# Layer 1 expert blocks of a decoder: TensorE's program written out, owners loaded singly, weight differences spread, half projections between transposes

## The chip, the core and the metric

The kernel runs on one core of a Trainium2 chip. The metric is the device time of one execution in microseconds. Engines are named as in the profile: PE is TensorE (PEld its weight loads, PEldq instructions that its sequencer handles), DVE is VectorE, ACT is ScalarE, POOL is GpSimd, SP is SyncE.

## What is computed

Two decoder layers over 16 x 128 tokens of 256 channels. Each layer is self attention, cross attention to a context, and a mixture of experts, each on a layer norm and added to the tokens:

```python
x = x + L0_attn(norm(x))            # linear attention
x = x + L0_xattn(norm(x), ctx)      # softmax, 16 heads of 16
x = x + L0_ffn(norm(x))             # 8 experts, 2 per token, gelu
x = x + L1_attn(norm(x))            # causal softmax, 16 heads of 16
x = x + L1_xattn(norm(x), ctx)      # softmax between the heads of a token pair
x = x + L1_ffn(norm(x))             # below

def L1_ffn(x):                      # 32 experts and 8 "zero" experts, 6 per token
    w = top6(softmax(x @ classifier.T) + correction) * 2.5
    out = x * w[:, 32:].sum(-1, keepdims=True)
    for e in range(32):
        gate, up = split(x @ Wgu[e].T)      # 256 -> 2 x 128
        out += w[:, e] * ((silu(gate) * up) @ Wd[e].T)
```

## The kernel before

The program is a row of stages, each a block in which every engine has its own written instruction stream; engines meet only at semaphores. Loops with a register index (`Fori`) run all groups but the last, which is written out behind the loop.

**Softmax attention** (`softmax_attention`, line 352, used for the first layer's cross attention as `xa_` and for the second layer's causal attention as `sa_`). A group is four tiles of 128 tokens in two halves; a step handles one tile with its 16 heads in four score banks. On each step TensorE computes the next step's scores, transposes the four banks of weights `p` (`turn_p`; two PSUM banks take turns, DVE copies three of the four out, ACT the last one), weighs the values, and projects (`output`). Work for the next half is put in between: on the first step of a half the normed rows are transposed (`turn`), ACT copies them (`turned`), TensorE projects keys and queries from them or the context (`keys`, `project`); DVE turns the key products into the masked operand, and only then takes the maximum of the fourth score bank, behind which stand the last exponentials on ACT. On the second step the values are projected. All these projections use the one PSUM bank `mx`.

**Routing** (`dispatch`, line 1779). For each of four groups of 512 tokens DVE computes the picks (`picks`), the rank of every token within its expert (`places`, after TensorE has counted), and sums for the output (`settle`). POOL then scatters the normed rows, 24 indirect transfers of 128 rows a group, to a list sorted by expert in blocks of 128 rows. Beside it the experts' weights, three stage buffers in turn, are split into a bf16 high part (ACT, `w_hi`) and the difference (DVE, `w_lo`), eight experts a group, the differences behind `settle`. SP reloads a buffer when its difference is done.

**Expert blocks** (`silu_blocks`, line 2025). 128 blocks of one expert (its owner) each, worked in 64 pairs, four pairs per loop body on TensorE (`BP`); DVE, ACT, POOL and SP have their whole programs written out. TensorE's work on a pair: transpose the rows (`turn`, 4 transposes), gate and up products (`first`, 12 products: high x high, high x low, low x high for two halves of the channels and two blocks), transpose the hidden rows (`turn_h`, 2), second products (`second`, 6). In one iteration stand `turn(m+3)`, the owners of pair m+2, `first(m+2)`, `second(m)`, `turn_h(m+1)`. The address of a weight depends on the block's owner, which TensorE's sequencer reads from SBUF into a register (`value_load`); `owners` loads two at a time, and a body begins with loading again the owners of its first two pairs, since registers are not carried over the loop's border:

```python
def body(i, last):
    es = {m: owners(i, m) for m in range(2)}
    for m in range(BP):
        if m + 3 < BP or not last:
            turn(i, m + 3)
        if m + 2 < BP or not last:
            es[m + 2] = owners(i, m + 2)
            first(i, m + 2, es[m + 2])
        second(i, m, es[m])
```

ACT splits off the high parts and applies silu, DVE forms the low parts and the product, SP loads rows four pairs ahead and stores results, POOL gathers the results of a group of tokens as soon as its blocks are stored, and DVE adds them, three at most per pair, six pairs later; the last group follows after the last pair.

## Time and profile before

| | |
|---|---|
| median of 3 runs | 1684.61 us (1683.84 to 1689.31) |
| profiled execution | 1686.63 us, span 1684.9 us |
| TensorE busy, weight loads | 1108.3 us (66%), 847.9 us (50%) |
| DVE, ACT, POOL busy | 848.6 (50%), 668.1 (40%), 700.6 us (42%) |
| mean granted clock of TensorE | 0.832 |
| DMA | 159.20 MB, mean 94 GB/s |

The span is the time from the first to the last instruction; the execution's own time holds a little more. A busy share is a mean over stages with different limits, so the stages are read one by one. A row of the timeline gives the start, the duration, engine and line, the written tile and what it was made from, how many instructions of a kind were merged (x4), and in brackets how long the engine had been idle and what released it; "issue" is idle time in which the engine waited for nothing that the profile shows. Rows with two instructions of a kind give the duration as least, median and most in ns, and the first and the last start.

### The profile page before, as it was taken

The page shows a single profiled execution, that of the slowest core. Times are in us where ns is not written, and L with a number is a line of the kernel's source. Part 1 is how long each engine was busy: PE and PEld are TensorE (multiplying, and loading weights), DVE is VectorE, ACT ScalarE, POOL GpSimd, SP SyncE. Part 2 cuts the span into 40 slices and gives each one's busy share as a digit, 9 for nine tenths or more (in the row PEclk, how much of TensorE's full clock was granted, in tenths as well). Part 3 has the DMA queues.
Part 4 walks back from the last instruction along what each step waited for, and adds up shares of the span by engine and source line. Part 5 has one row for each costly group of instructions (what it writes and reads, how often), then busy time and mean ns, then how long its engine had stood idle before and what let it go on. Part 6 is the DMA issues. An engine that isn't in the chain of part 4 may idle for free. (4 is left out here: it accounts for less than half of the span.)

```text
span 1684.9 us, 29453 instructions
## 1 busy us (share of the span) xinstructions
PE 1108.3 (66%) x8711; PEld 847.9 (50%) x8712; DVE 848.6 (50%) x2060; ACT 668.1 (40%) x2342; POOL 700.6 (42%) x837
## 2 busy tenths in 40 slices
PE   4785888652999999288884688751110467777650
PEld 2553666541888888156652466531110355555530
DVE  2544666551565555268864465437665122344542
ACT  1222767410444555156661576622221233333320
POOL 2774455325881000366644344314666100055244
PEclk9898999755999999789998799875555688888885
DMA  8224333003341110300004365323443233365433
GB/s 272 75 83 136 113 112 113 1 25 118 116 142 56 47 41 32 99 26 25 25 1 92 56 117 109 56 53 114 150 144 120 85 107 112 105 181 165 143 116 99
DMA packets 129741, 159.20 MB, mean 94 GB/s; under 512 B 13648, under 2 KB 106126, under 8 KB 129664
## 3 DMA queue, kind: packets, MB, share of 16 engines
q1 hardware_dynamic: 114816, 119.68, 25.0%
q0 software_dynamic: 14848, 38.59, 7.2%
q8 instruction: 36, 0.59, 0.1%
q14 instruction: 41, 0.34, 0.1%
HBM read 88.72 MB, written 72.88 MB: 96 GB/s over the span
## 5 line engine op out<-in xcount | busy, mean ns | idle before, releaser
L2098 POOL DMA_INDIRECT se_got<-back,m_place x96 | 97.2, 1012 | 248.0 <-DMA back<-se_yr 202.7
L1855 POOL DMA_INDIRECT sent<-rt_n_xn,m_place x96 | 101.2, 1054 | 61.1 <-DVE m_place L1930 33.1
L1059 ACT ACTIVATE ha_p<-ha_sc,ha_nm 128x128 f32<-128x128 f32 x256 | 92.0, 410 | 68.6 <-PE ha_tp L1157 49.1
L608 ACT ACTIVATE sa_p<-sa_sc,sa_nm 128x128 f32<-128x128 f32 x256 | 91.4, 394 | 64.9 <-DVE sa_nm L489 36.9
L918 POOL TENSOR_TENSOR ha_p<-ha_p,ha_rz 128x512 f32<-128x512 f32 x64 | 65.3, 1041 | 114.3 <-DVE ha_rz L953 114.3
L608 ACT ACTIVATE xa_p<-xa_sc,xa_nm 128x128 f32<-128x128 f32 x256 | 91.5, 395 | 47.4 <-PE xa_tp L692 33.4
L1643 DVE TENSOR_TENSOR gb_hb<-gb_ph,sp_b 128x512 f32<-128x512 f32 x92 | 63.6, 692 | 90.9 <-PE gb_ph L1727 89.0
L2200 PE MATMUL se_pg<-m_wh,se_xh 128*128 x256 | 80.4, 314 | 42.1 <-issue 26.7
L445 POOL DMA_INDIRECT sa_got<-back_rows,place x32 | 33.0, 1030 | 179.3 <-POOLq L32 170.5
L2190 PE MATMUL se_px<-ident,se_xr 128*128 128x128 f32 x256 | 46.3, 313 | 89.1 <-issue 45.5
L1727 PE MATMUL gb_ph<-gb_xh,sp_wh 128*128 128x256 bf16 x368 | 101.4, 276 | 0.7 <-issue 0.7
L1727 PE MATMUL gb_ph<-gb_xh,sp_wl 128*128 128x256 bf16 x368 | 101.3, 275 | 0.0
L1727 PE MATMUL gb_ph<-gb_xl,sp_wh 128*128 128x256 bf16 x368 | 101.3, 275 | 0.0
L2164 ACT ACTIVATE se_yr<-se_py 128x512 f32<-128x512 f32 x64 | 38.2, 597 | 153.8 <-PE se_py L2217 153.8
L436 POOL TENSOR_TENSOR xa_p<-xa_p,xa_rz 128x512 f32<-128x512 f32 x64 | 65.1, 1044 | 72.9 <-DVE xa_rz L493 72.9
L2110 DVE TENSOR_TENSOR se_hf<-se_sg,se_pg 128x256 f32<-128x256 f32 x64 | 26.9, 421 | 134.6 <-ACT se_sg L2154 134.5
L436 POOL TENSOR_TENSOR sa_p<-sa_p,sa_rz 128x512 f32<-128x512 f32 x64 | 67.1, 1071 | 57.5 <-DVE sa_rz L493 57.4
L1677 ACT ACTIVATE gb_hf<-gb_hb 128x512 f32<-128x512 f32 x92 | 57.8, 629 | 75.5 <-DVE gb_hb L1643 75.5
L2106 DVE TENSOR_TENSOR se_xl<-se_px,se_xh 128x512 bf16<-128x512 f32 x64 | 44.3, 692 | 77.0 <-ACT se_xh L2148 76.6
L2190 PEld LDWEIGHTS se_px<-ident,se_xr 128*128 128x128 f32 x256 | 35.0, 161 | 93.1 <-issue 93.0
L2200 PE MATMUL se_pg<-m_wh,se_xl 128*128 x256 | 80.1, 313 | 0.0
L2200 PE MATMUL se_pg<-m_wl,se_xh 128*128 x256 | 80.1, 313 | 0.0
(397 smaller groups left out, 3449.2 us busy)
## 6 DMA issues: line engine op xcount, KB each, us to landing
sent<-sp_zero SPq DMA_DIRECT2D x8, 2048.0 KB, 7.9
se_xr<-sent SPq DMA_DIRECT2D x64, 256.0 KB, 2.9
back<-se_yr SPq DMA_DIRECT2D x64, 256.0 KB, 3.2
rt_stage<-in_L_ffn_w SPq DMA_DIRECT2D x32, 384.0 KB, 4.3
sp_stage<-in_L_ffn_w SPq DMA_DIRECT2D x32, 256.0 KB, 2.6
sp_stage<-in_L_ffn_w POOLq DMA_DIRECT2D x32, 256.0 KB, 3.0
sent_rows<-sp_zero SPq DMA_DIRECT2D x1, 5888.0 KB, 19.2
gb_xr<-sent_rows SPq DMA_DIRECT2D x23, 256.0 KB, 2.8
```

What stands on the lines that cost most here:

```text
L436: pool.tensor_tensor(p[:, b], p[:, b], rz[:, b, :].unsqueeze(2).to_broadcast([P, 4, P]), ALU.mult).then_inc(S["scaled"], 1)
L608: op = act.activation(p[:, b, j, :], sc[b][:, j, :], ACT.Exp, bias=nm[:, b, j:j + 1], accum_out=z[:, b, j:j + 1])
L918: pool.tensor_tensor(p[:, b], p[:, b], rz[:, b, :].unsqueeze(2).to_broadcast([P, 4, P]), ALU.mult).then_inc(S["scaled"], 1)
L1059: op = act.activation(p[:, b, j, :], sc[b][:, j, :], ACT.Exp, bias=nm[:, b, j:j + 1], accum_out=z[:, b, j:j + 1])
L1643: dve.tensor_tensor(hb[:, u % 2], ph[u % 4][:], b1, ALU.add).then_inc(S["biased"], 1)
L1677: act.activation(hf[:, u % 2], hb[:, u % 2], ACT.Gelu_apprx_tanh)
L1727: op = pe.matmul(ph[u % 4][:, j, :], W[w][:, bass.ds(e * 2, 1), at:at + P].rearrange("p a n -> p (a n)"), x[:, m % 4, kc, :], start=(n == ...
L1855: pool.indirect_dma_start(out=M["sent"], out_offset=bass.IndirectOffsetOnAxis(ap=M["place"][:, g * TG + t, c:c + 1], axis=0), in_=Bs[g % 2 ...
L2098: pool.indirect_dma_start(out=got[:, t, c, :], out_offset=None, in_=M["back"][0:2 * done[g] * P, :], in_offset=bass.IndirectOffsetOnAxis(a ...
L2106: dve.tensor_tensor(xl[:, m % 2], px[m % 2][:], xh[:, m % 2], ALU.subtract).then_inc(S["xlo"], 1)
L2190: op = pe.transpose(px[m % 2][:, c, a, :], xr[:, m % NX, a, c * P:(c + 1) * P], K["ident"][:])
L2200: op = pe.matmul(pg[m % 2][:, a, :], x[:, m % 2, kc, a, :], part(w, es[a], kc * C), start=(n == 0), stop=(n == 3 * KC - 1))
```

## The change

In `softmax_attention` ACT copies the transposed normed rows before the first exponentials of the step instead of behind them. On TensorE the key products of the next half, and on second steps the first half of the value products, are cut in halves; one half comes between the second and the third bank's transposes of `p`, the other after the fourth. In `dispatch` DVE forms the first three differences of a group between picks and places, from the second group on. In `silu_blocks` the loop of TensorE becomes straight code over 64 pairs: waits against constants, each owner loaded once, from a constant address, one after the first block's six products of a pair and one after the second block's, for the pair after it.

```diff
@@ ACT, softmax_attention
             def body(i, last):
                 for t, h, first, follows, more, ahead in steps(last):
+                    if first and more:
+                        turned(i, h + 1)
                     for b in range(U):
                         if follows:
                             exponentials(i, t + 1, b)
-                        if b == 0 and first and more:
-                            turned(i, h + 1)
@@ TensorE, softmax_attention
-            def project(what, src, full):
-                for c in range(KC):
+            def project(what, src, full, halves=range(KC)):
+                for c in halves:
...
-                op.then_inc(full, 1)
+                if KC - 1 in halves:
+                    op.then_inc(full, 1)
...
-            def turn_p(i, t):
-                for b in range(U):
+            def turn_p(i, t, units):
+                for b in units:
                     pe.wait_ge(S["scaled"], i * UG + U * t + b + 1)
...
-                    turn_p(i, t)
+                    turn_p(i, t, (0, 1))
                     if first and more:
                         pe.wait_ge(S["mx_act"], i * 4 + 2 * h + 3)
-                        keys(i, h + 1)
+                        keys(i, h + 1, (0,))
                     if not first and more:
-                        values(0)
+                        values(0, (0,))
+                    turn_p(i, t, (2, 3))
+                    if first and more:
+                        keys(i, h + 1, (1,))
+                    if not first and more:
+                        values(0, (1,))
                     weigh(i, t)
@@ DVE, dispatch (AHEAD = 3)
+            def low_weights(es):
+                for e in es:
+                    dve.wait_ge(M["s"]["w_hi"], e + 1)
+                    dve.tensor_tensor(M["wl"][:, e, :], stage[:, e % 3, :], M["wh"][:, e, :], ALU.subtract).then_inc(M["s"]["w_lo"], 1)
...
                 picks(g)
+                if g:
+                    low_weights(split_of(g)[:AHEAD])
                 places(g)
                 settle(g)
-                for e in split_of(g):
-                    dve.wait_ge(M["s"]["w_hi"], e + 1)
-                    dve.tensor_tensor(M["wl"][:, e, :], stage[:, e % 3, :], M["wh"][:, e, :], ALU.subtract).then_inc(M["s"]["w_lo"], 1)
+                low_weights(split_of(g)[AHEAD if g else 0:])
@@ TensorE, silu_blocks
-            def owners(i, m):
-                return [pe.value_load(M["owner"][0:1, bass.ds((i * BP + m) * 2 + a, 1)], min_val=0, max_val=NR1 - 1) for a in range(2)]
+            es = {}
+
+            def owner(b):
+                if b < NB1:
+                    es[b] = pe.value_load(M["owner"][0:1, b:b + 1], min_val=0, max_val=NR1 - 1)
...
-            def first(i, m, es):
-                pe.wait_ge(S["xlo"], i * BP + m + 3)
-                pe.wait_ge(S["prod"], i * BP + m + 1)
+            def first(m):
+                pe.wait_ge(S["xlo"], m + 3)
+                pe.wait_ge(S["prod"], m + 1)
                 for a in range(2):
                     n = 0
                     for kc in range(KC):
                         for x, w in ((xh, "wh"), (xh, "wl"), (xl, "wh")):
-                            op = pe.matmul(pg[m % 2][:, a, :], x[:, m % 2, kc, a, :], part(w, es[a], kc * C),
+                            op = pe.matmul(pg[m % 2][:, a, :], x[:, m % 2, kc, a, :], part(w, es[2 * m + a], kc * C),
                                            start=(n == 0), stop=(n == 3 * KC - 1))
                             n += 1
+                    if a == 0:
+                        owner(2 * m + 2)
                 op.then_inc(S["gu"], 1)
+                owner(2 * m + 3)
...
             pe.wait_ge(M["s"]["w_lo"], NR1)
-            turn(0, 0)
-            turn(0, 1)
-            first(0, 0, owners(0, 0))
-            turn(0, 2)
-            first(0, 1, owners(0, 1))
-            turn_h(0, 0)
-            bodies(pe, body)
+            owner(0)
+            owner(1)
+            turn(0)
+            turn(1)
+            first(0)
+            turn(2)
+            first(1)
+            turn_h(0)
+            for m in range(NP):
+                if m + 3 < NP:
+                    turn(m + 3)
+                if m + 2 < NP:
+                    first(m + 2)
+                second(m)
+                if m + 1 < NP:
+                    turn_h(m + 1)
```

## Rows read from the trace of the kernel before

**Rows 1.** Table of stretches: start:end, us, busy (instructions) per engine, clock, DMA share, GB/s.

```profile
1389.69:1409.20 19.51, 14.07 (x96) 11.35 (x97) 5.79 (x12) 6.77 (x16) 0.00 (x0) 0.83 0.34 108
1485.26:1504.78 19.52, 14.06 (x97) 11.31 (x97) 8.53 (x18) 6.77 (x16) 13.70 (x14) 0.83 0.66 191
165.00:312.00 147.00, 121.61 (x1188) 89.28 (x1186) 96.64 (x217) 105.71 (x530) 72.49 (x82) 1.00 0.29 97
```

**Rows 2.** Timeline of TensorE in the expert blocks: first body, inside one, last body.

```profile
1332.27 0.89 PE L2190 MATMUL se_px<-ident,se_xr 128*128 128x128 f32 x4 [2.92 <-issue]
...
1400.41 0.28 PE L2200 MATMUL se_pg<-m_wh,se_xh 128*128 x1 [0.62 <-issue]
...
1619.04 0.90 PE L2190 MATMUL se_px<-ident,se_xr 128*128 128x128 f32 x4 [2.40 <-issue]
```

**Rows 3.** Chain that ended last, two runs of twelve first products: start, us, what.

```profile
1391.54 2.74 PE se_pg L2200 x12
...
1403.96 1.48 PE se_pg L2200 x12
```

**Rows 4.** Rows of TensorE's sequencer: owner loads (whole stage, loop, tail), then second products' waits.

```profile
L2180 PEldq TENSOR_LOAD <-m_owner x192: 294/299/937, 1320.7 to 1623.0; - x192
...
L2180 PEldq TENSOR_LOAD <-m_owner x2: 298/298/298, 1402.2 to 1403.0; - x2
...
L2180 PEldq TENSOR_LOAD <-m_owner x2: 296/298/300, 1622.3 to 1623.0; - x2
...
L2214 PEldq EVENT_SEMAPHORE  x2: 51/51/51, 1401.3 to 1404.8; - x2
...
L2214 PEldq EVENT_SEMAPHORE  x2: 51/51/51, 1621.5 to 1624.8; - x2
```

**Rows 5.** Timeline of one pair: transposes of hidden rows, and their low part.

```profile
1398.97 0.38 PE L2209 MATMUL se_ph<-ident,se_hf 128*128 128x128 f32 x2
...
1400.48 0.42 DVE L2114 TENSOR_TENSOR se_hl<-se_ph,se_hh 128x256 bf16<-128x256 f32 x1
```

**Rows 6.** Timeline of POOL: a gather of results, and the pause before it.

```profile
1636.60 1.00 POOL L2098 DMA_INDIRECT se_got<-back,m_place  x1 [0.30 <-issue]
```

**Rows 7.** Page, part 3: an instruction queue, packets, MB, share of 16 engines.

```profile
q8 instruction: 36, 0.59, 0.1%
```

**Rows 8.** Timeline of the routing stage's second group: places, differences, first scatter on POOL.

```profile
1187.84 0.18 DVE L1900 TENSOR_SCALAR rt_cap<-rt_nb 128x32 f32<-128x32 f32 x1
...
1201.77 2.69 DVE L1975 TENSOR_TENSOR m_wl<-rt_stage,m_wh 128x768 bf16<-128x768 f32 x3
...
1215.46 0.96 DVE L1975 TENSOR_TENSOR m_wl<-rt_stage,m_wh 128x768 bf16<-128x768 f32 x1 [2.27 <-ACT m_wh L1990]
...
1196.09 1.04 POOL L1855 DMA_INDIRECT sent<-rt_n_xn,m_place  x1 [5.58 <-DVE m_place L1930]
```

**Rows 9.** Timeline of a first step in xa, its context load (DMA issues), and sa's like.

```profile
202.50 0.38 SPq L428 DMA_DIRECT2D xa_cT<-in_ctx_T  x1
...
xa_cT<-in_ctx_T SPq DMA_DIRECT2D x8, 256.0 KB, 2.9
...
204.24 0.66 PE L650 MATMUL xa_mx<-ident,xa_n_xn 128*128 128x128 f32 x4
...
205.37 0.37 ACT L608 ACTIVATE xa_p<-xa_sc,xa_nm 128x128 f32<-128x128 f32 x1 [2.26 <-PE xa_tp L692]
...
206.76 0.61 ACT L594 ACTIVATE xa_xnT<-xa_mx 128x512 f32<-128x512 f32 x1
...
207.80 1.89 PE L656 MATMUL xa_mx<-xa_cT,w_L_xattn_Wk 128*128 128x256 f32 x8
...
209.73 1.41 DVE L499 SCALAR_TENSOR_TENSOR xa_kk<-xa_mx,w_L_xattn_bk,evenodd 128x512 f32<-128x512 f32 x2 [1.28 <-PE xa_mx L656]
...
211.77 0.37 ACT L608 ACTIVATE xa_p<-xa_sc,xa_nm 128x128 f32<-128x128 f32 x1 [1.12 <-DVE xa_nm L489]
...
841.67 1.41 DVE L499 SCALAR_TENSOR_TENSOR sa_kk<-sa_mx,w_L_attn_bk,evenodd 128x512 f32<-128x512 f32 x2 [1.29 <-PE sa_mx L656]
```

More of the change, by code:

```diff
@@ L657, in project, with keys, values @@
                                        start=(kc == 0), stop=(kc == KC - 1))
-                op.then_inc(full, 1)
-            def keys(i, h):
-                if ctx_dram is not None:
+                if KC - 1 in halves:
+                    op.then_inc(full, 1)
+            def keys(i, h, halves=range(KC)):
+                if ctx_dram is not None and 0 in halves:
                     pe.wait_ge(S["ctx_in"], i * 32 + h * 16 + 16)
-                project("wk", cT, S["k_full"])
-            def values(t):
-                for kc in range(KC):
+                project("wk", cT, S["k_full"], halves)
+            def values(t, halves=range(KC)):
+                for kc in halves:
                     op = pe.matmul(mx2[:, t], cT[:, kc, t * P:(t + 1) * P], W["wv"][:, kc, :], start=(kc == 0), stop=(kc == KC - 1))
@@ L1785, in dispatch @@
     ROWS = NB1 * P
+    AHEAD = 3
     with ExitStack() as ctx:
@@ L2029, in silu_blocks @@
     NP = NB1 // 2
-    BP = 4
     I = I1
@@ L2057, in silu_blocks @@
         block = ctx.enter_context(nc.Block())
-        def bodies(eng, body):
-            with eng.Fori(0, NP // BP - 1) as i:
-                body(i, False)
-            body(NP // BP - 1, True)
         def two(rows_of_pair):
@@ L2178, in _, with turn @@
         def _(pe):
-            def owners(i, m):
-                return [pe.value_load(M["owner"][0:1, bass.ds((i * BP + m) * 2 + a, 1)], min_val=0, max_val=NR1 - 1) for a in range(2)]
             def part(w, e, at):
                 return M[w][:, bass.ds(e, 1), at:at + C].rearrange("p a n -> p (a n)")
-            def turn(i, m):
-                pe.wait_ge(rows[m % NX], (i + m // NX) * 16 + 16)
-                pe.wait_ge(S["xlo"], i * BP + m + 1)
+            es = {}
+            def owner(b):
+                if b < NB1:
+                    es[b] = pe.value_load(M["owner"][0:1, b:b + 1], min_val=0, max_val=NR1 - 1)
+            def turn(m):
+                pe.wait_ge(rows[m % NX], m // NX * 16 + 16)
+                pe.wait_ge(S["xlo"], m + 1)
                 for c in range(KC):
@@ L2199, in first, with turn_h @@
                         for x, w in ((xh, "wh"), (xh, "wl"), (xl, "wh")):
-                            op = pe.matmul(pg[m % 2][:, a, :], x[:, m % 2, kc, a, :], part(w, es[a], kc * C),
+                            op = pe.matmul(pg[m % 2][:, a, :], x[:, m % 2, kc, a, :], part(w, es[2 * m + a], kc * C),
                                            start=(n == 0), stop=(n == 3 * KC - 1))
                             n += 1
+                    if a == 0:
+                        owner(2 * m + 2)
                 op.then_inc(S["gu"], 1)
-            def turn_h(i, m):
-                pe.wait_ge(S["prod"], i * BP + m + 3)
-                pe.wait_ge(S["lo"], i * BP + m + 1)
+                owner(2 * m + 3)
+            def turn_h(m):
+                pe.wait_ge(S["prod"], m + 3)
+                pe.wait_ge(S["lo"], m + 1)
                 for a in range(2):
@@ L2210, in turn_h, with second @@
                 op.then_inc(S["h_turned"], 1)
-            def second(i, m, es):
-                pe.wait_ge(S["lo"], i * BP + m + 3)
-                pe.wait_ge(S["y_out"], i * BP + m + 1)
+            def second(m):
+                pe.wait_ge(S["lo"], m + 3)
+                pe.wait_ge(S["y_out"], m + 1)
                 for a in range(2):
                     for n, (h, w) in enumerate(((hh, "wh"), (hh, "wl"), (hl, "wh"))):
-                        op = pe.matmul(py[m % 2][:, a, :], h[:, m % 2, a, :], part(w, es[a], KC * C), start=(n == 0), stop=(n == 2))
+                        op = pe.matmul(py[m % 2][:, a, :], h[:, m % 2, a, :], part(w, es[2 * m + a], KC * C), start=(n == 0), stop=(n == 2))
                 op.then_inc(S["used"], 1)
-            def body(i, last):
-                es = {m: owners(i, m) for m in range(2)}
-                for m in range(BP):
-                    if m + 3 < BP or not last:
-                        turn(i, m + 3)
-                    if m + 2 < BP or not last:
-                        es[m + 2] = owners(i, m + 2)
-                        first(i, m + 2, es[m + 2])
-                    second(i, m, es[m])
-                    if m + 1 < BP or not last:
-                        turn_h(i, m + 1)
-            pe.wait_ge(M["s"]["w_lo"], NR1)
-            turn(0, 0)
-            turn(0, 1)
-            first(0, 0, owners(0, 0))
-            turn(0, 2)
-            first(0, 1, owners(0, 1))
-            turn_h(0, 0)
-            bodies(pe, body)
+            pe.wait_ge(M["s"]["w_lo"], NR1)
+            owner(0)
[14 more added lines that the diff above has]
+                    turn_h(m + 1)
 NE0, TOP0, H0 = 8, 2, 1024
```

## The prediction, made before the change was run

> **What bounds the kernel now.** I read the table of stretches first, then TensorE's timeline, the chain of waits and the rows of TensorE's sequencer. The stretch that the change rewrites is the loop over the layer 1 blocks. Four pairs take 19.5 us there, of which TensorE is busy 14.1, DVE 5.8 and ACT 6.8; in a stretch with gathers DVE reaches 8.5 and POOL 13.7 [rows 1]. So no engine is full, and TensorE's granted clock is 0.83. The timeline says why: before the first transpose of every loop body TensorE is idle for 2.9 us and waits for nothing that the profile shows; before a first product inside a body it is 0.62 us [rows 2]. From 1332.27 to 1619.04 lie 15 bodies, 60 pairs, so 4.78 us a pair [rows 2]. The chain shows a second cost: twelve products take 2.74 us after such a gap and 1.48 us elsewhere [rows 3], about 0.21 and 0.11 us apiece (less the last one's own tail). That is the half and the full clock. A pair is 12 + 6 products and 4 + 2 transposes; at the full clock's pitch its array work is 24 x 0.11 = 2.64 us, at the half clock's 24 x 0.213 = 5.1 us.
>
> The rows of the sequencer name the gap: TENSOR_LOAD, 192 of them at a median of 299 ns [rows 4]. Sixteen bodies load twelve owners each, two pairs of them twice. The load itself isn't the whole price: inside the loop two loads start 0.75 us apart, in the straight tail of the program, with a constant address, 0.65 us [rows 4], since register operations and an assertion follow each. The sequencer handles these in line, and no product is issued meanwhile. The waits of two consecutive second products start 3.5 us apart in the loop and 3.3 us apart in the straight tail [rows 4], both more than 2.64. **Inside a body the sequencer is the bound, and at its border the four extra loads.**
>
> **The blocks written out.** In steady state a pair still issues two loads, so placing them singly takes no sequencer time away: it only spreads the gap. What goes is the border of the body: four loads, the branch, and the half clock that follows. The new period comes from the straight tail. Its 3.3 us hold two loads (1.3), twelve products, six products and two transposes, but no transposes of rows; their issue lies between nothing and the 4 x 0.11 us that they take on the array. I take **3.35 us**. The upper end is 3.5, the loop's own, which holds everything and dearer loads; the lower is 3.2, that less twice the 0.1 that a load saves, and less 0.1 for waits against constants.
> 60 pairs: 60 x (4.78 - 3.35) = 85.8 us less. Ahead of them the first border goes, 2.9 us [rows 2]. The first four owners are hidden already by other waits. After them the last body loads one pair of owners less, 1.3 us. Together **90.0 us** less.
>
> Does another engine then bind? ACT needs 6.8 / 4 = 1.7 us a pair and DVE 8.5 / 4 = 2.1 where gathers are summed [rows 1], 2.9 if it sums three a pair as its program allows. The tightest dependence is from the transposes of the hidden rows, 1398.97, to the difference that ends at 1400.90 [rows 5]: 1.9 us, then the second products. Between them the sequencer issues twelve products and two loads: 1.3 us, two thirds of the 2.0 that a pair takes without loads, and 1.3, together 2.6. So some 0.7 us of slack remains. Transfers: the share of 0.34 without gathers becomes 0.34 x 19.5 / 13.4 = 0.49; the gathers' own 0.66 - 0.34 = 0.32 on top makes 0.81 [rows 1]. The gathers of one group are 24 x 1.30 = 31 us on POOL [rows 6], and a group's twelve pairs will last 40 us where they last 57 now. So the six pairs that DVE waits before it sums still suffice (20 us against about 15 until the first tile's six have landed). After the last product 24 gathers remain as now: the tail is unchanged.
>
> **The clock.** It fell only behind idle stretches like the 2.9 us at the border. The written-out program has gaps of about 0.6 us at the loads, as the inside of a body has now, where the clock holds. A stretch of 147 us in the first cross attention, with TensorE busy for 121.6, was granted 1.00 throughout [rows 1]. I take the full clock in the sum and price its loss below.
>
> **Straight code must be fetched.** Over the whole span the larger instruction queue moved 36 blocks, 0.59 MB [rows 7]. No row shows what a program sixteen bodies long adds to that. I cost it at nothing, because the straight tail ran its 3.3 us a pair with no gap of its own; the other end is a stall per former body as long as a border's, 15 x 2.9 = 44 us. A gain is excluded, since the border's gap is counted already. The Trainium skill, "Runtime: NRT & Kernel Launch", section "Instruction fetch mechanics", says that a program streams in 16 KiB blocks and that crossing one is mostly hidden; 0.59 MB in 36 blocks agrees. The Trainium skill, "DMA: Bandwidth & Descriptors", section "Latency and other measured facts", puts a floor of about 600 ns on a tensor_load, which speaks against the change: by it two loads would make the pair about 0.6 us longer than my sum, 1614 us in all. The row has 299 ns [rows 4], so the row stands.
>
> **The weight differences.** In the routing stage DVE's chain paces POOL: POOL waits 5.6 us for the places of each later group [rows 8]. Three of eight differences move ahead of the places. They lie bare there: the first operation of the places has no idle time before it that could cover 2.7 us [rows 8]. What comes back is the tail of the group: the eight now run from 1201.77 to 1216.42, 14.65 us, mostly waiting for the next weights, because a stage buffer is reloaded only after its difference. With three done early, SP reloads those buffers during the places. Then three differences run at once (2.7) and two stand behind a reload, at most 2.3 + 0.96 each [rows 8]: 9.2 us at the longest. Groups 1 and 2 each give back 14.65 - 9.2 - 2.7 = 2.75 or more, the last group only pays 2.7 before its places, and POOL's last 24 scatters set the end: 2 x 2.75 - 2.7 = 2.8 us less at least. If the two reloads overlap, as their issue allows, one wait of 2.3 goes in each group, and it is 7.4. I take **4 us**; ends 0 and 7. The differences of the last group stay behind its scatters.
>
> **The attention stages.** On the first step of each half ACT is idle 2.26 us before its exponentials, which wait for the transposed products, while the normed rows (204.24 + 0.66) could be copied [rows 9]. Now it copies them at 206.76, so the key products wait until 207.80 and end at 209.7; DVE stands idle 1.28 us for them, and the last exponentials behind DVE 1.12 us [rows 9]. After the change the copy runs from about 205.0 to 205.6, half of the key products (0.95 us of 1.89) fills TensorE's wait for DVE's copy, and the rest ends about 0.95 us sooner. The next score waits for the queries, which follow those exponentials, so the step is shorter by that. I take 0.9 us; it can't exceed the 1.28, and 0.4 if the second half stands behind the transposes. Both stages have seven such steps, and the causal stage shows 1.29 at the same place [rows 9]: 14 x 0.9 = **12.6 us** less, ends 6 and 16. A new wait comes with it: the first half of the keys now stands ahead of two transposes in TensorE's queue, behind the context. That is issued at 202.50 and lands after 2.9 us, 205.4 [rows 9], just before 205.6; late context would hold those transposes, and with them DVE's copy and ACT. For the half values in the other steps I count nothing: the weighing waits there for ACT's copy.
>
> **Sum.** 90.0 + 4 + 12.6 = 106.6 us. The profiled execution took 1686.6 us (span 1684.9), 2.0 above the median of 1684.6. The gains come off the median: **1578 us**; a profiled execution would be near 1580.
>
> **Rivals.**
> Loads hidden, 9%: the sequencer works ahead of the array, so queued products cover the loads and the array's 2.64 binds, say 2.75: 60 x 0.6 = 36 us more, 1542. For it: the loads are spread. Against it: 3.3 us in the straight tail, where the array had work queued. The Trainium skill, "TensorE: Matmul & The Clock Gate", table at its start, gives TensorE a queue of 64 instructions, which is what this rival would draw on.
> The clock still falls, 14%: the gaps of 0.6 us suffice, and a quarter of the stretch runs at the half clock, as now (5.1 us of 19). A pair then averages 1 / (0.74 / 3.35 + 0.26 / 5.1) = 3.68 us, 20 us more: 1598; half of the stretch, 4.04 us and 1619. Against it: inside a body such gaps leave twelve products at 1.48 us [rows 3].
> Fetches uncovered, 5%: up to 44 us, 1578 to 1622. For it speaks only that the stage has run no straight program of that length so far.
> Slower, 3%: each single load drains the array. If the sequencer may read its register only when the products before it are done, 0.65 us and a restart of about 0.2 stand bare twice a pair, and with the clock down to half a pair is 5.1 + 1.7 = 6.8 us: 60 x 2.0 = 121 us more than now, less 20 elsewhere, 1786. It ends above the time before once a pair exceeds 4.78 + 20 / 60 = 5.1 us. For it: the longest loads take 937 ns. Against it: the median is 299 with products queued [rows 4].
> The change does less than it says, 5%: the compiler keeps the loop's address work and a pair stays at 3.5 or above, and the attention steps give nothing: 1600.
>
> **How the numbers follow.** The forecast has 64%: its terms' ends give 3.2 and 3.5 us a pair (-9, +9), 7 and 0 (-3, +4), 16 and 6 (-3, +7), so 1563 to 1598. To hold 8 in 10 the range takes in part of the hidden loads and the milder clock cases: 1550 to 1605. A change within 0.3%, about 5 us, can't be told from none here. Faster 0.96, same 0.01, slower 0.03: all cases but the draining loads, and a remnant of mixed ones, stay well below 1679.
>
> **What would show it.** 128 TENSOR_LOADs instead of 192, starting 0.65 us apart from what follows; no idle of 2.9 us in the stage; a granted clock of 1.00 there; second products 3.35 us apart; places of the last group about 4 us sooner against the start of the routing; DVE's wait for key products down from 1.3 to about 0.3 us. Wrong would be: a pair at 2.7 us (loads were hidden), half-clock rows between the loads, or attention steps of unchanged length.

## The result, and the profile after

The changed kernel takes **1574.43 us** (median of 4, 1570.9 to 1580.72) where the kernel before, beside it on the same chip, takes 1685.36 (1683.84 to 1689.31): ratio **0.934** [0.931, 0.938]. The forecast was 1578 us, its range 1550 to 1605. The profiled execution of the changed kernel has a span of 1579.0 us, that of before 1684.9.

The stages, cut at the first and the last instruction that writes a stage's own tiles (the routing ends with the first load of block rows, the blocks with the last eviction of their results), in us:

| stage | before | after | difference | forecast |
|---|---|---|---|---|
| start to first cross attention | 137.66 | 137.57 | -0.1 | 0 |
| first cross attention | 184.14 | 176.79 | -7.35 | -6.3 |
| routing of layer 0 and its blocks | 354.60 | 353.55 | -1.0 | 0 |
| causal attention (with the 4.67 ahead of it) | 218.00 | 215.06 | -2.94 | -6.3 |
| second cross attention | 236.44 | 236.87 | +0.4 | 0 |
| routing of layer 1 | 185.86 | 181.00 | -4.86 | -4 |
| expert blocks of layer 1 | 315.62 | 225.18 | -90.44 | -90.0 |
| last gathers and sums | 52.63 | 53.00 | +0.4 | 0 |
| span | 1684.9 | 1579.0 | -105.9 | -106.6 |

The bulk came from where it was forecast. First two stretches of the written-out blocks, four pairs long, without and with gathers (start:end, us, busy per engine, clock, DMA share, GB/s); they answer to the first two of [rows 1]:

```profile
1339.00:1352.40 13.40, 11.72 (x101) 9.32 (x100) 5.79 (x12) 6.65 (x17) 0.00 (x0) 1.00 0.54 167
1460.00:1473.40 13.40, 11.63 (x98) 9.01 (x96) 8.73 (x19) 6.56 (x16) 10.36 (x11) 1.00 0.82 243
```

Nearly the same busy times of DVE and ACT as in [rows 1] now lie in 13.4 us instead of 19.5; the granted clock is 1.00, the upper of its two levels (2.4 GHz; 0.50 is 1.2), and the DMA shares of 0.54 and 0.82 stand beside the 0.49 and 0.81 that were forecast. TensorE's timeline, the fourth pair's rows, one pair, and the last pair's rows:

```profile
1312.64 0.60 PE L2198 MATMUL se_px<-ident,se_xr 128*128 128x128 f32 x4
...
1474.79 0.60 PE L2198 MATMUL se_px<-ident,se_xr 128*128 128x128 f32 x4
1477.20 0.28 PE L2228 MATMUL se_py<-m_wh,se_hh 128*128 x1 [0.46 <-issue]
1477.86 0.38 PE L2220 MATMUL se_ph<-ident,se_hf 128*128 128x128 f32 x2
1478.08 0.60 PE L2198 MATMUL se_px<-ident,se_xr 128*128 128x128 f32 x4
...
1513.37 0.60 PE L2198 MATMUL se_px<-ident,se_xr 128*128 128x128 f32 x4
```

From 1312.64 to 1513.37 lie 60 pairs: **3.35 us** a pair, where [rows 2] give 4.78. The 2.9 us ahead of a body are gone; one idle stretch a pair is left, 0.46 us ahead of the second products, with nothing that the profile shows to wait for. The table of waits says the same of the whole stretch, TensorE before and then after (us in total, times, longest):

```profile
PE se_px L2190 <- issue: 43.1, 15, 2.9
PE se_pg L2200 <- issue: 26.1, 30, 1.2
PE se_pg L2200 <- DVE se_hf L2110: 14.7, 15, 1.1
```

```profile
PE se_py L2228 <- issue: 27.9, 60, 1.0
PE se_py L2228 <- DVE se_hl L2119: 2.0, 2, 1.7
```

The sequencer's rows, of the whole stage and of two loads near 1479 (least, median and most in ns; first and last start), and the page's line on the larger instruction queue (blocks, MB, share of 16 engines):

```profile
L2191 PEldq TENSOR_LOAD <-m_owner x128: 295/302/854, 1300.9 to 1514.9; - x128
...
L2191 PEldq TENSOR_LOAD <-m_owner x2: 838/841/844, 1478.4 to 1480.2; - x2
```

```profile
q8 instruction: 51, 0.84, 0.2%
```

There are 128 loads for 192 [rows 4], and 51 instruction blocks for 36 [rows 7]. The slowest pair of the stage, 4.37 us from 1478.08, is the one with the two loads of 0.84 us.

### The profile page after: what moved, and what is told of

It reads as the page before. It is cut to its first block and busy times, and to the rows that moved or that the text cites. A ratio compares the mean times of both kernels' runs of the same rounds, so it can differ in the third digit from the quotient of the medians.

```text
span 1579.0 us, 28960 instructions
## 1 busy us (share of the span) xinstructions
PE 1076.1 (68%) x8711; PEld 818.0 (52%) x8712; DVE 850.8 (54%) x2060; ACT 666.0 (42%) x2342; POOL 704.7 (45%) x837
## 5 line engine op out<-in xcount | busy, mean ns | idle before, releaser
L1653 DVE TENSOR_TENSOR gb_hl<-gb_hf,gb_hh 128x512 bf16<-128x512 f32 x92 | 73.1, 794 | 0.6 <-ACT gb_hh L1685 0.6
L2208 PE MATMUL se_pg<-m_wh,se_xh 128*128 x256 | 70.6, 276 | 1.3 <-DVE se_xl L2111 0.7
L1747 PE MATMUL gb_py<-sp_wh,gb_hh 128*128 x368 | 70.3, 273 | 0.3 <-DVE gb_hl L1653 0.3
L1747 PE MATMUL gb_py<-sp_wl,gb_hh 128*128 x368 | 70.2, 273 | 0.0
L1747 PE MATMUL gb_py<-sp_wh,gb_hl 128*128 x368 | 70.2, 273 | 0.0
L2208 PE MATMUL se_pg<-m_wh,se_xl 128*128 x256 | 70.1, 274 | 0.0
```

Source lines behind the costliest of these rows:

```text
L1653: dve.tensor_tensor(hl[:, u % 4], hf[:, u % 2], hh[:, u % 4], ALU.subtract).then_inc(S["lo"], 1)
L1747: op = pe.matmul(py[m % 2][:, a * C:(a + 1) * C], h[:, u % 4, j, a * P:(a + 1) * P], W[w][:, bass.ds(e * 2 + 1, 1), at:at + C].rearrange(" ...
L2208: op = pe.matmul(pg[m % 2][:, a, :], x[:, m % 2, kc, a, :], part(w, es[2 * m + a], kc * C), start=(n == 0), stop=(n == 3 * KC - 1))
```

## The experiments

Theory at this point: TensorE's sequencer is the bound of a pair, with 2.0 us for its products and 0.65 for each of two loads; the three parts of the change add up. Rivals: the place of the loads is what helps; their time is hidden by queued products; the attention gain hangs on one edit alone. The names in the table are those of the experiments below. What they gave, from their traces (us; the blocks' pair is the mean of 60, from the fourth pair's transposes to the last pair's):

| kernel | first cross attn. | causal attn. | routing | blocks | a pair | ratio to before |
|---|---|---|---|---|---|---|
| before | 184.1 | 213.3 | 185.9 | 315.6 | 4.78 | 1 |
| changed | 176.8 | 210.4 | 181.0 | 225.2 | 3.35 | 0.934 [0.931, 0.938] |
| together | 175.8 | 207.7 | 179.1 | 224.5 | 3.33 | 0.935 [0.933, 0.936] |
| twice | 176.3 | 207.2 | 180.5 | 326.8 | 4.97 | 0.994 [0.992, 0.996] |
| no_assert | 175.8 | 207.6 | 180.5 | 196.5 | 2.87 | 0.919 [0.918, 0.921] |
| four_at_once | 176.1 | 208.3 | 179.8 | 194.7 | 2.84 | 0.916 [0.915, 0.918] |
| later_sums | 176.2 | 210.4 | 180.5 | 189.1 | 2.76 | 0.915 [0.914, 0.917] |
| blocks_only | 182.1 | 213.5 | 184.5 | 224.6 | 3.32 | 0.949 [0.947, 0.951] |
| dispatch_only | 181.5 | 212.5 | 179.7 | 318.3 | 4.81 | 0.996 [0.994, 0.998] |
| att_only | 176.1 | 206.1 | 185.4 | 316.3 | 4.79 | 0.993 [0.990, 0.995] |
| att_turned | 182.3 | 212.8 | 185.9 | 315.7 | 4.79 | 1.001 [0.999, 1.002] |
| att_halves | 187.4 | 219.9 | 185.6 | 317.2 | 4.78 | 1.005 [1.003, 1.007] |
| whole_values | 176.3 | 205.3 | 180.2 | 224.4 | 3.32 | 0.935 [0.933, 0.937] |
| best | 176.2 | 208.8 | 174.7 | 190.8 | 2.78 | 0.910 [0.908, 0.912] |

### Does it matter where the loads stand?

```diff
-                    if a == 0:
-                        owner(2 * m + 2)
                 op.then_inc(S["gu"], 1)
-                owner(2 * m + 3)
...
                 if m + 2 < NP:
+                    owner(2 * m + 4)
+                    owner(2 * m + 5)
                     first(m + 2)
```

> The changed kernel, but both owners of a pair are loaded together ahead of its first products, as before the change; the program stays written out. Theory (the sequencer's issue bounds a pair and the place of a load is no matter): a pair stays at 3.35 us, the whole within 5 us of the changed kernel's 1574, the ratio to before 0.932 to 0.938. Rival (loading singly is what keeps the array fed and the clock up): the gap of 1.3 us in one piece costs 0.15 us or more a pair, a lower clock in part of the stage, 1584 us or more.

Measured: 3.33 us a pair, 0.935. The place is no matter; what the change brought in the blocks is the loop's border. What the border was made of stands in the rows of the sequencer of before, at the border of 1348 us, the branch and then the loads up to the first transpose at 1351.78:

```profile
L2061 PEldq COMPARE_BRANCH  x1: 208/208/208, 1348.2 to 1348.2; - x1
...
L2180 PEldq TENSOR_LOAD <-m_owner x4: 297/300/306, 1348.6 to 1350.9; - x4
```

The branch with its register operations takes 0.4 us, the four repeated loads with theirs 3.0. A body of four pairs went from 19.12 to 13.38 us. By subtraction, as an estimate, 3.4 of these 5.7 us are the border's instructions, 0.6 the cheaper issue inside a body (four times 3.5 [rows 4] against 3.35), and the last 1.7 about what one pair at the half clock costs, 5.1 us in place of 3.5. By this, half of the gain is loads that are no longer repeated, and little of it the branch.

With both loads together only the row of the gap changes, from the second products to the first ones (PE se_pg <- issue: 30.2 us, 58 times, longest 0.7), and the clock stays at full.

### What does a load cost?

```diff
                     es[b] = pe.value_load(M["owner"][0:1, b:b + 1], min_val=0, max_val=NR1 - 1)
+                    es[b, 1] = pe.value_load(M["owner"][0:1, b:b + 1], min_val=0, max_val=NR1 - 1)
```

> The changed kernel, but every owner is loaded twice, the second time into a register that nothing reads: 256 TENSOR_LOADs. Theory (nothing hides a load): 2 x 0.65 us more a pair, 4.65 us, 60 x 1.3 = 78 us more, 1652 us at the full clock. Rival (queued products cover part of a load): less, down to 3.35 us and 1574 if all is covered. Second rival (gaps of 1.3 us let the clock fall): half-clock stretches between the loads and up to 5.5 us a pair, 1700 us.

Measured: 4.97 us a pair, 0.994. Nothing hides a load; the rival of the queue falls. The pair is 0.3 longer than the theory's 4.65. The sequencer's rows of the repeated kernel tell why:

```profile
L2191 PEldq TENSOR_LOAD <-m_owner x81: 297/308/1074, 1399.3 to 1599.7; - x81
...
L2192 PEldq TENSOR_LOAD <-m_owner x80: 294/302/927, 1400.6 to 1598.6; - x80
```

The medians are those of single loads, but 50 of the 256 loads took over 0.4 us, most near 0.7, all at the last two load places of a pair; with some 0.4 us each they make 20 us, the missing 0.3 a pair. The four pairs of this stage without a long load, at the full clock throughout, took 4.63 to 4.71 us, the theory's 4.65. In the changed kernel 8 of 128 are that long, in the kernel before 11 of 192. What makes a load long isn't settled. The clock was 0.96 and 0.92 in two stretches of this stage (1320 to 1400 and 1400 to 1600), with TensorE idle for 1.4 us on average, 1.9 at most, before the second products: the half clock shows again, but in small part; pairs with one long load that ran at the full clock took mostly 4.9 to 5.3 us, so the missing 0.3 is there without it.

The other direction, loads without the test of their bounds:

```diff
-                if b < NB1:
-                    es[b] = pe.value_load(M["owner"][0:1, b:b + 1], min_val=0, max_val=NR1 - 1)
+                if b < NB1 and b % 1 == 0:
+                    _, v = nc.values_load_multi_w_load_instructions(M["owner"][0:1, b:b + 1], engines=(mybir.EngineType.PE,), min_val=0, max_val=NR1 - 1, skip_runtime_bounds_check_because="DVE caps the owners")
+                    es.update({b + j: v[j] for j in range(1)})
```

> The changed kernel, but the 128 loads go without the test of their bounds: a TENSOR_LOAD stays, the register operation and the assertion behind it go. Theory (sequencer time of any kind counts): about 0.29 of the 0.65 us of each load goes, a pair falls from 3.35 to 2.77 us, 60 x 0.58 = 35 us less than the changed kernel, 1540 us. Rival (the load's own read is what the products wait for, and the register operations lie beside it): 3.35 us and 1574 stay. Second rival (other engines bind from about 3 us on: DVE's sums, the gathers, the chain over the hidden rows): 2.9 to 3.1 us a pair, 1548 to 1560.

Measured: a median pair of 2.75 us, a mean of 2.87, 0.919: 28.7 us less in the blocks. Of the 0.65 us of a load in the changed kernel, by the start times of the sequencer's rows, 0.36 go to the load, 0.21 to the register operation and 0.08 to the assertion; twice the last two is 0.58 a pair, and the median pair fell by 0.56 (3.31 to 2.75). So the sequencer's time counts whatever it is spent on. Then the load itself, four owners at a time:

```diff
-                if b < NB1:
-                    es[b] = pe.value_load(M["owner"][0:1, b:b + 1], min_val=0, max_val=NR1 - 1)
+                if b < NB1 and b % 4 == 0:
+                    _, v = nc.values_load_multi_w_load_instructions(M["owner"][0:1, b:b + 4], ...)
+                    es.update({b + j: v[j] for j in range(4)})
```

> As no_assert, but one load reads four owners into four registers, every second pair: 32 TENSOR_LOADs. Theory: with 0.3 to 0.6 us for such a load the sequencer needs 2.0 + 0.15 to 0.35 us a pair and the array's 2.64 us bounds: 2.65 to 2.75 us a pair, 1535 us. If four owners cost four reads (1.2 us a load): 2.65 to 2.8 us all the same, with a gap at every second pair. Rival (DVE, the gathers or the chain over the hidden rows bind before the array): 2.9 to 3.1 us a pair, 1548 to 1560, with waits for DVE in place of the idle issue.

```profile
L2191 PEldq TENSOR_LOAD <-m_owner x32: 327/332/607, 1297.7 to 1477.6; - x32
```

Four owners in one load take 332 ns, one takes 302. The Trainium skill, "Runtime: NRT & Kernel Launch", section "Instruction fetch mechanics", puts a TENSOR_LOAD at about 200 ns a register even for bulk. An estimate by that figure is 0.8 us for four registers; this load, from SBUF, took 0.33.

Measured: a median pair of 2.73 us, a mean of 2.84. In a stretch without gathers TensorE was busy all the time, and its only waits from 1310 to 1475 are four for DVE:

```profile
1310.00:1390.00 80.00, 80.00 (x709) 68.80 (x707) 42.43 (x89) 48.19 (x118) 0.00 (x0) 1.00 0.61 189
```

```profile
PE se_py L2229 <- DVE se_hl L2119: 6.4, 4, 2.4
```

No idle issue is left. At that point the array bounds, as the theory has it (24 x 0.11 = 2.64), but four slow pairs remain, of 3.8 to 5.2 us, one with each of these waits. DVE's waits from 1300 to 1485 in this kernel say for what:

```profile
DVE se_hf L2115 <- ACT se_sg L2159: 54.4, 43, 1.5
...
DVE xs L2127 <- DMA se_got<-back,m_place: 6.1, 4, 2.3
```

DVE stood at the sum of a gather that had not landed, and TensorE's second products behind it. The prediction's remark that six pairs suffice held at 3.35 us a pair (no such wait in the changed kernel) and no longer at 2.73.

```diff
-                ready = sum(m >= d + 6 for d in done) * TG * TOP1
+                ready = sum(m >= d + 8 for d in done) * TG * TOP1
```

> As four_at_once, but DVE begins a group's sums eight pairs behind the group's last block where it was six. Theory (four pairs of 3.8 to 5.2 us there had DVE at a gather that had not landed, 6.1 us together): those waits go, a mean pair falls from 2.84 to 2.75 us, 6 us less than four_at_once's 1546: 1540. Rival (the wait only moves, since DVE has the same sums to do and the gathers keep their pace): 1546.

```profile
DVE xs L2127 <- DMA se_got<-back,m_place: 1.7, 1, 1.7
```

Measured: one such wait of 1.7 us is left, the pair is 2.76 and the blocks 5.5 us shorter than in four_at_once. The whole doesn't show it (0.915 beside 0.916, inside both intervals): in the profiled execution the other stages together took 4.5 us longer, 2.1 of them in the causal attention, for a reason that comes below. So the gain is shown for the stage alone, in one execution.

### Do the parts add up?

Each of the three alone on the kernel before; the edits are those of the change. First the blocks:

```diff
-            bodies(pe, body)
+            for m in range(NP):
+                if m + 3 < NP:
+                    turn(m + 3)
...
```

> The kernel before with the written-out blocks alone. Theory (the parts add up, the blocks hold the bulk): from the first row load to the last eviction 225 us as in the changed kernel, 90 us less than before; the whole 1595 us, ratio 0.944 to 0.948. Rival (part of the gain in the stage comes from weight differences that are ready earlier): 230 us or more in the stage, 1600 us or more.

Measured: blocks 224.6 us, 0.949, 1598 us. The stage gains the same 91 us without the earlier differences. The ratio lies just outside the expected 0.944 to 0.948, by less than its own interval.

```diff
+                if g:
+                    low_weights(split_of(g)[:AHEAD])
                 places(g)
...
```

> The kernel before with the three early differences alone. Theory: places of groups 1, 2, 3 at +2, -2, -5.5 us against before, the row loads 4.5 to 5 us sooner, all of it kept to the end: 0.9970 to 0.9974. Rival (the blocks stage absorbs it, since its beginning waits for something else): 0.999 to 1.0.

Measured: the routing 179.7 us, 5 to 6 less than in the kernels without the edit (184.5 to 185.9), 0.996 [0.994, 0.998]. It is kept to the end: the interval leaves out the rival's 0.999. (In the profiled execution the blocks took 318.3 us, 2.7 longer than in before, with the same code there.)

Then both attention edits, ACT's and TensorE's, whose diffs stand in the next section:

> The kernel before with the edits of the attention stages alone. Theory: 0.85 us less for two steps in steady state, first cross attention 7 us shorter, causal attention 5 to 6 us shorter when its first scores don't meet the half clock: 12 to 13 us less, ratio 0.9925 to 0.9932. Rival (the 2.94 us of the causal stage in the changed kernel are what the edit gives there, its longer beginning belongs to the edit): 10 us less, 0.994, and the first scores again at 1.9 us for four mask products.

Measured: the first cross attention 176.1, the causal attention 206.1, 0.993. Here the causal stage gains 6 to 7 us, not the 2.94 of the changed kernel's profile. (The second cross attention, which no edit touches, took 240.3 us in this execution, and 236.4 to 237.3 in the profiles of all other kernels; why isn't known.) The three ratios' gains, 0.051 + 0.004 + 0.007 = 0.062, stand beside the whole's 0.066: the parts add up within their intervals.

### Which attention edit carries the gain?

```diff
+                    if first and more:
+                        turned(i, h + 1)
                     for b in range(U):
...
-                        if b == 0 and first and more:
-                            turned(i, h + 1)
```

> The kernel before with ACT's earlier copy of the transposed rows alone; the key products stay whole behind the transposes. Theory (in the trace of before the key products start right when the last transposes end, 207.31 + 0.49 = 207.80, so they wait for their place in the queue and not for the copy, which ended at 207.37): within 2 us of before, ratio 0.999 to 1.001. Rival (the prediction's reading, the copy holds the keys): most of the 12 us, 0.993 to 0.995.

The timeline of a first step with ACT's copy moved and the key products whole, TensorE's products, ACT's copy and DVE's masked operand; it answers to [rows 9]:

```profile
205.17 0.66 PE L650 MATMUL xa_mx<-ident,xa_n_xn 128*128 128x128 f32 x4
...
205.86 0.60 ACT L594 ACTIVATE xa_xnT<-xa_mx 128x512 f32<-128x512 f32 x1 [1.82 <-PE xa_mx L650]
...
208.24 0.66 PE L692 MATMUL xa_tp<-ident,xa_p 128*128 128x128 f32 x4 [0.54 <-DVE xa_pT L515]
...
208.74 1.89 PE L656 MATMUL xa_mx<-xa_cT,w_L_xattn_Wk 128*128 128x256 f32 x8
...
210.67 0.75 DVE L499 SCALAR_TENSOR_TENSOR xa_kk<-xa_mx,w_L_xattn_bk,evenodd 128x512 f32<-128x512 f32 x1 [1.28 <-PE xa_mx L656]
```

The copy comes 1.8 us sooner against the first transposes (0.69 us behind them here, 2.52 in [rows 9]), and the keys don't: 3.57 us behind them here, 3.56 in [rows 9]. DVE waits the same 1.28 us. Measured 1.001, every step as long as before. The copy did not hold the keys.

```diff
-                    turn_p(i, t)
+                    turn_p(i, t, (0, 1))
...
-                        keys(i, h + 1)
+                        keys(i, h + 1, (0,))
...
+                    turn_p(i, t, (2, 3))
+                    if first and more:
+                        keys(i, h + 1, (1,))
```

> The kernel before with the halved key and value products alone; ACT copies the transposed rows at its old place, behind the first four exponentials. Theory (neither edit works alone): the first half of the keys needs the bank that the copy frees, in the trace of before at 207.37, and holds the third bank's transposes from 206.12 to about 208.6; less the half that no longer follows behind the transposes, a first step is 1.0 to 1.7 us longer, 14 to 24 us in all, ratio 1.008 to 1.014. Rival (the halves carry the gain and the place of the copy is no matter): 0.992 to 0.994.

```profile
207.07 0.66 PE L650 MATMUL xa_mx<-ident,xa_n_xn 128*128 128x128 f32 x4
...
209.59 0.60 ACT L594 ACTIVATE xa_xnT<-xa_mx 128x512 f32<-128x512 f32 x1
...
210.32 1.13 PE L656 MATMUL xa_mx<-xa_cT,w_L_xattn_Wk 128*128 128x256 f32 x4 [1.72 <-ACT xa_xnT L594]
...
211.29 1.04 PE L693 MATMUL xa_tp<-ident,xa_p 128*128 128x128 f32 x8
...
213.23 1.41 DVE L499 SCALAR_TENSOR_TENSOR xa_kk<-xa_mx,w_L_xattn_bk,evenodd 128x512 f32<-128x512 f32 x2 [0.61 <-PE xa_mx L656]
```

Now the copy does hold them: the first half waits 1.72 us for it and the transposes stand behind. Measured 1.005: slower, but by about 8 us and not 14 to 24; two steps of the first cross attention take 20.9 us where 20.2 were. The expectation had left out that the last two banks' transposes, once late, run in one piece (x8), since DVE has emptied both buffers meanwhile. So neither edit gains alone; the copy is the halves' condition.

```diff
-                    if not first and more:
-                        values(0, (0,))
                     turn_p(i, t, (2, 3))
...
-                        values(0, (1,))
+                        values(0)
```

> The changed kernel, but the value products of the second steps stand whole behind the transposes, as before. Theory (the weighing waits for ACT's copy there, so the halves of the values bring nothing): within 2 us of the changed kernel, two steps of the first cross attention stay at 19.4 us, of the causal attention at 21.1. Rival (the halved values carry the 0.66 us by which the second steps became shorter, 9.45 to 8.79): 20.0 and 21.7 us, 1580 to 1584 us.

Measured: two steps take 19.34 us (19.38 in the changed kernel) in the first, 21.05 (21.07) in the causal attention; 0.935. The halved values bring nothing.

### A faster version

```diff
-                if g:
-                    low_weights(split_of(g)[:AHEAD])
+                ahead = AHEAD if g < NG - 1 else 0
+                low_weights(split_of(g)[:ahead])
                 places(g)
                 settle(g)
-                low_weights(split_of(g)[AHEAD if g else 0:])
+                low_weights(split_of(g)[ahead:])
```

> As later_sums, and the three early differences stand in the first three groups and not in the last. Theory (a group pays some 2 us for them once and gives 6 back at the next group's places; the last group only pays): places of the last group 6 us sooner than in the changed kernel, of which POOL, with 33.7 us of scatters a group, keeps 4 to 6: 1535 us, ratio 0.909 to 0.912. Rival (POOL's scatters bind at once and the early differences hold back its first group): places come sooner, the row loads don't, 1540.

First scatters of the four groups on POOL with what they waited for: the first and the last two of the kernel before (the second is in [rows 8]), all of the changed kernel, all of this one:

```profile
1156.18 1.09 POOL L1855 DMA_INDIRECT sent<-rt_n_xn,m_place  x1 [14.91 <-DVE m_place L1930]
...
1235.88 1.04 POOL L1855 DMA_INDIRECT sent<-rt_n_xn,m_place  x1 [5.59 <-DVE m_place L1930]
1275.27 0.99 POOL L1855 DMA_INDIRECT sent<-rt_n_xn,m_place  x1 [6.97 <-DVE m_place L1930]
```

```profile
1145.20 1.09 POOL L1862 DMA_INDIRECT sent<-rt_n_xn,m_place  x1 [14.91 <-DVE m_place L1937]
1187.17 1.05 POOL L1862 DMA_INDIRECT sent<-rt_n_xn,m_place  x1 [6.90 <-DVE m_place L1937]
1222.98 1.04 POOL L1862 DMA_INDIRECT sent<-rt_n_xn,m_place  x1 [1.66 <-DVE m_place L1937]
1258.65 0.99 POOL L1862 DMA_INDIRECT sent<-rt_n_xn,m_place  x1 [2.03 <-DVE m_place L1937]
```

```profile
1147.37 1.09 POOL L1862 DMA_INDIRECT sent<-rt_n_xn,m_place  x1 [17.34 <-DVE m_place L1937]
1183.03 1.04 POOL L1862 DMA_INDIRECT sent<-rt_n_xn,m_place  x1 [1.94 <-DVE m_place L1937]
1218.81 1.04 POOL L1862 DMA_INDIRECT sent<-rt_n_xn,m_place  x1 [1.94 <-DVE m_place L1937]
1252.11 0.97 POOL L1862 DMA_INDIRECT sent<-rt_n_xn,m_place  x1 [0.80 <-DVE m_place L1937]
```

From the first to the last group's start it is 119.1 us before (1156.18 to 1275.27), 113.5 in the changed kernel, 104.7 here, 2.4 of which come back at the later first start. POOL's wait is down to 0.8 to 1.9 us a group: its own scatters are next. The routing takes 174.7 us, 6.3 less than in the changed kernel. Measured: **1537.7 us, 0.910** [0.908, 0.912], faster than both kernels.

## Why the prediction was right, point by point

**The bound and the blocks: right, and for its reason.** The forecast -90.0 came out as -90.44. Its terms: 60 pairs by 4.78 - 3.35, forecast 85.8, measured 86.0; ahead of the fourth pair's transposes 2.9, measured 3.8 (15.6 us from the first row load before, 11.8 after); behind the last pair's 1.3, measured 0.6. The pair of 3.35 was read off the straight tail [rows 4], which already ran the program that the change makes of the whole stage, but for the transposes of rows; the tail's 3.3 and the median pair of 3.31 agree. That the sequencer bounds was argued then and is shown now: the pair follows the sequencer's instructions up (twice) and down (no_assert) nearly one for one, until the array binds at 2.73 (four_at_once). That spreading the loads brings nothing itself is shown by together.

**Loads hidden: fell.** Queued products can't cover the loads in the mean, since the sequencer needs 2.0 + 2 x 0.65 of the pair's 3.35 us whatever the order; where the loads stand only decides where the gap shows (together).

**The clock: as forecast.** It is 1.00 in both stretches of the stage shown above; gaps of 0.4 to 0.5 us do not lower it.

**Fetches: no cost found.** 15 more instruction blocks went through the larger queue, and 60 straight pairs ran at 3.35 us with no idle stretch over 1.0 us but those behind a late product of DVE. "Loads that drain the array" and "does less than it says" fall by the same rows.

**The price of a load.** The Trainium skill, "DMA: Bandwidth & Descriptors", section "Latency and other measured facts", has about 600 ns. The trace has 302 ns for the instruction and about 650 with the register operation and the assertion that follow it, which no_assert takes away. The sum by rows was right.

**The weight differences: right in kind, a little small.** Forecast -4 (0 to 7), measured -4.9 and, alone, 5 to 6. Between the starts of the groups on POOL before, 39.9, 39.8 and 39.4 us, and after, 42.0, 35.8 and 35.7: the first early differences cost 2.1 (forecast 2.7), and two groups gain 4.0 and 3.7 net (forecast 2.75 or more).

**The attention: size nearly right, reason wrong.** Forecast -12.6; the two stages gave -7.35 and -2.94 in the profiles. In undisturbed steps two took 20.23 and then 19.38 us in the first cross attention, 21.92 and 21.07 in the causal one: 0.85 a first step for the 0.9 forecast, and DVE's wait for the key products fell from 1.28 to 0.42. The changed kernel's timeline of a first step:

```profile
202.45 0.66 PE L650 MATMUL xa_mx<-ident,xa_n_xn 128*128 128x128 f32 x4
...
203.15 0.60 ACT L594 ACTIVATE xa_xnT<-xa_mx 128x512 f32<-128x512 f32 x1 [1.82 <-PE xa_mx L650]
...
203.87 1.13 PE L656 MATMUL xa_mx<-xa_cT,w_L_xattn_Wk 128*128 128x256 f32 x4
...
206.02 1.03 PE L656 MATMUL xa_mx<-xa_cT,w_L_xattn_Wk 128*128 128x256 f32 x4
...
207.09 1.41 DVE L499 SCALAR_TENSOR_TENSOR xa_kk<-xa_mx,w_L_xattn_bk,evenodd 128x512 f32<-128x512 f32 x2 [0.42 <-PE xa_mx L656]
```

From the first transposes to DVE's operand it is 4.64 us, 5.49 in [rows 9]. The failed step is the sentence that ACT copies the rows at 206.76, "so the key products wait until 207.80". They waited there for the last transposes, in the trace of before:

```profile
207.31 0.66 PE L692 MATMUL xa_tp<-ident,xa_p 128*128 128x128 f32 x4 [0.54 <-DVE xa_pT L515]
```

Four transposes keep the next ones 0.49 us behind them in the same step (204.24 to 204.73), and 207.31 + 0.49 is 207.80; the copy had ended at 207.37. att_turned confirms it: with the copy early and nothing else, the keys start no sooner. The gain is that half of the keys fills TensorE's wait for DVE's copy of `p`, which the prediction named second; the early copy only makes that possible. The new wait that it priced, late context, was not seen in any step of the profiled execution.

The 7.35 of the first cross attention is in part luck: in the profiles of the kernels without either edit or with ACT's alone that stage took 181.5 to 182.3 us, and 184.1 in before, whose last two steps took 17.96 us and 15.9 in those; with both edits it took 175.8 to 176.8. That is about 6 us, a little under the forecast's 6.3.

**The causal stage's missing 3 us** were in no term. From the first to the last weighing it gained 5.2 us, 160.6 to 155.4; its beginning was 2.2 us longer. Before, then after, the first projection of queries, the first scores, and the clock of that stretch:

```profile
705.86 1.99 PE L656 MATMUL sa_mx<-sa_xnT,w_L_attn_w_attn 128*128 128x256 f32 x8 [1.61 <-DVE sa_kk L499]
708.78 1.04 PE L677 MATMUL sa_sc<-sa_mask,identb 128*128 128x512 bf16 x4 [0.93 <-ACT sa_qT L600]
...
705.86:711.03 5.17, 4.24 (x29) 2.67 (x30) 0.07 (x1) 2.12 (x3) 0.00 (x0) 1.00 0.00 0
```

```profile
697.65 3.78 PE L656 MATMUL sa_mx<-sa_xnT,w_L_attn_w_attn 128*128 128x256 f32 x8 [1.61 <-DVE sa_kk L499]
702.36 1.89 PE L678 MATMUL sa_sc<-sa_mask,identb 128*128 128x512 bf16 x4 [0.93 <-ACT sa_qT L600]
...
697.65:702.82 5.17, 4.24 (x10) 2.71 (x11) 0.00 (x0) 1.34 (x3) 0.00 (x0) 0.50 0.00 0
```

The same instructions, behind idle stretches of 22.65 and 22.92 us, ran at the full clock before and at half after. In the runs with both attention edits the stage's beginning, up to its first weighing, took 48.1 to 53.2 us, while the weighings that follow spanned 155.3 to 155.4 in each (160.6 in before). That is the spread of the causal column above. The beginning follows the mean granted clock in it: 48.1 to 48.9 us at 0.69, 50.0 to 51.1 at 0.62 to 0.67, 51.6 to 53.2 at 0.58, and 52.2 at 0.64 in att_halves. att_only, at 48.8, and later_sums, at 53.2, have the same attention code, and without any attention edit the beginning took 50.0 to 51.1, so the spread belongs to no edit. What makes the clock come back sooner or later isn't known.

**The sum: close, in part by luck.** The span fell by 105.9 us for 106.6. The blocks carry it, and rightly. But the causal attention fell 3.4 us short for a reason in no term, and the first cross attention (1.1 more than forecast), the unchanged routing of layer 0 (1.0), the routing of layer 1 (0.9) and the blocks (0.4) happened to make up most of that. Between the medians beside each other the gain is 110.9 us.

## What to carry to other kernels

When an engine is idle and waits for nothing, count its sequencer's time: register loads, register operations and assertions stand in line with the products, and where a pair of blocks needs 2.0 us of issue, two checked loads of 0.65 are two fifths of the time, wherever they stand. Writing a loop out removed its border here, 3.0 us of repeated loads and 0.4 of branch; dropping the bounds test and loading four registers at once removes most of the rest, until the array binds. Before moving one operation earlier, ask whether its consumer waits for it or for its place in the queue: here moving it alone gave nothing, and the edit that needs it, alone, cost 8 us.

## What the runs showed that was not expected

- One load of four registers takes 332 ns, a load of one 302.
- A few register loads take 0.4 to 1.1 us in every kernel (8 of 128 in the changed one); with four loads a pair they were 50 of 256, always the pair's last two. The cause is open.
- The half clock behind a long idle stretch ends at a time that differs from execution to execution: the same first scores of a stage took 1.04 or 1.89 us for four masks, and moved the stage by up to 5 us.
